# Routed experts of the first mixture: the expert's up weights as the stationary operand, x as the moving one

## The chip, the cores and the metric

One NeuronCore of a Trainium2 chip runs the whole program. The metric is the device time of one execution in microseconds (us). The engines are named as the profile names them: PE is TensorE (PEld its weight loads, PEq its sequencer), DVE is VectorE, ACT is ScalarE, POOL is GpSimd, and SP issues DMAs. A matmul takes a stationary operand, which is loaded first, and streams a moving operand past it.

## The reference

A stack of four blocks, each x = x + layernorm(block(layernorm(x))), on 4 x 1024 rows of 256: linear attention, a first mixture of experts, softmax attention, a second mixture of experts. What is changed lies in the routed experts of the first mixture, with H = 256, inner width I = 512, E = 8 experts and two experts for each row:

```
g = jnp.einsum('th,eih->tei', xt, wg)
u = jnp.einsum('th,eih->tei', xt, wu)
h = jax.nn.silu(g) * u
y = jnp.einsum('tei,ehi->teh', h, wd)
routed = jnp.einsum('te,teh->th', w, y)
```

The kernel computes this only for the two experts that a row was sent to.

## The kernel before, in words

The program runs stage after stage. Stage names head the tile names: `m0fs` is the shared expert of the first mixture, `m0fx` its routed experts, `sa` the softmax attention, `m1fx` the routed experts of the second mixture.

The rows of x were scattered by expert into 72 tiles of 128 rows (`SLOT_TILES`). `routed_experts` walks over the 72 tiles in straight-line code (no loop on the chip). All eight experts' weights lie in one SBUF tensor, `m0w_all`, and a tile's expert is a number that PE reads: once in eight tiles it loads a word (`find`), and shifts and masks the three bits of the tile out of it. A slice of the weights, `w.up(half, e, k, first, last)` or `w.down(half, e, k)`, is therefore at an address that depends on a register. Every matrix is kept as a high and a low 16-bit half, and a product is done three times (`three`): high by high, low by high, high by low. K is 256, so `KD` = 2 blocks; the inner width of 512 is `KF` = 4 blocks of 128.

For one tile i PE does, in its order: `gate_up(i)`, 6 products with a half of the turned x as stationary operand and 512 columns of the expert's weights moving; `turn_hidden(i - 1)`, 4 transposes of the inner rows of the tile before, into the PSUM bank `ht_ps`; `turn(i + 2)`, 2 transposes of x; `line_up(i)`, 6 more products of 512 columns; `find(i + 1)`; `down(i - 2)`, 12 products with the turned inner rows as stationary operand and 256 columns of the down weights moving.

ACT does `silu(i)` (the gate), `hidden_high(i - 1)` (PSUM `ht_ps` to the high half `ht`) and `high(i + 2)` (for x). DVE does `hidden_low(i - 1)`, `multiply(i)` (gate by linear part, into `hidden`), `low(i + 2)` and `finish(i - 2)` (scales y). SP loads the tiles of x, POOL scatters y with an indirect DMA. The order on each engine is written out by hand and semaphores hold them together. `lin_ps`, `xt_ps` and `y_ps` have two banks each, `gate_ps` one, `ht_ps` one.

The same function serves the second mixture, where the inner width is 192 and `WIDE` is true: gate and linear part are one product of 384 columns, the inner rows are 2 blocks of 96, and the code keeps the old order. The shared expert (`shared_expert`) already has its weights stationary: `up` there does 4 blocks of 6 products of 128 columns for the gate and as many for the linear part, and `hidden` comes out turned. Its weights' addresses are constants.

Of the kernel before, what the change touches and what calls it, by code (L numbers as in the profile page):

```python
# [8 lines left out]
ALU = mybir.AluOpType  # L9
ACT = mybir.ActivationFunctionType  # L10
AX = mybir.AxisListType

P = 128
# [3 lines left out]
KD = D // P  # L17
# [9 lines left out]
def ge(eng, sem, value):  # L27

    if not (isinstance(value, int) and value <= 0):
        eng.wait_ge(sem, value)  # L30
# [1633 lines left out]
def routed_experts(core, name, w, x_rows, y_rows, expert_of):  # L1664


    nc = core.nc
    F, KF, ROWS = w.F, w.KF, w.ROWS
    n = SLOT_TILES
    WIDE = 2 * F <= 512  # L1670
    ROWS_HELD = 8
    with Phase(nc, name) as ph:
        x_in = [ph.sb(f"x_in{j}", [P, ROW]) for j in range(ROWS_HELD)]
        xt = [[ph.sb(f"xt_{x}{j}", [P, KD, P], F16) for x in ("high", "low")] for j in range(2)]
        gate = [ph.sb(f"gate{j}", [P, F]) for j in range(2)]
        hidden = [ph.sb(f"hidden{j}", [P, F]) for j in range(2)]
        ht = [[ph.sb(f"ht_{x}{j}", [P, KF, P], F16) for x in ("high", "low")] for j in range(2)]
        y_sb = [ph.sb(f"y_sb{j}", [P, D]) for j in range(2)]
        xt_ps = [ph.ps() for j in range(2)]
        lin_ps = [ph.ps() for j in range(2)]  # L1680
        gate_ps = [lin_ps[j][:, F:2 * F] for j in range(2)] if WIDE else [ph.ps()] * 2
        ht_ps = ph.ps()
        y_ps = [ph.ps() for j in range(2)]
        s = {k: ph.sem(k) for k in ("x_turned", "xt_high", "xt_low", "gated", "lined", "silu_done",
                                    "hidden_done", "h_turned", "ht_high", "ht_low", "downed", "y_done")}
# [3 lines left out]
        def blocks(ap):  # L1689

            return ap.rearrange("p (k t) -> p k t", t=P)

        with ph.block() as block:
            @block.sync
            def _(sp):
                for i in range(n):
                    if i >= ROWS_HELD:
                        sp.wait_ge(y_stored[i % 2], ((i - ROWS_HELD) // 2 + 1) * 16)
                    sp.dma_start(x_in[i % ROWS_HELD][:, :], x_rows[i, :, :]).then_inc(x_loaded[i % ROWS_HELD], 16)
# [11 lines left out]
            @block.scalar  # L1711
            def _(act):
                def high(i, j):
                    act.wait_ge(s["x_turned"], i + 1)
                    ge(act, s["lined"], i - 1)
                    nc.scalar.activation(xt[j][0][:, :, :], blocks(xt_ps[j][:, 0:D]), ACT.Copy)\
                        .then_inc(s["xt_high"], 1)

                def silu(i, j):
                    act.wait_ge(s["lined" if WIDE else "gated"], i + 1)  # L1720
                    ge(act, s["hidden_done"], i - 1)
                    nc.scalar.activation(gate[j][:, :], gate_ps[j][:, 0:F], ACT.Silu, scale=1.0 / W_SCALE)\  # L1722
                        .then_inc(s["silu_done"], 1)

                def hidden_high(i, j):
                    act.wait_ge(s["h_turned"], i + 1)
                    ge(act, s["downed"], i - 1)
                    nc.scalar.activation(ht[j][0][0:ROWS, :, :], blocks(ht_ps[0:ROWS, 0:KF * P]), ACT.Copy)\  # L1728
                        .then_inc(s["ht_high"], 1)

                high(0, 0)
                high(1, 1)
                for i in range(n):
                    silu(i, i % 2)
                    if i >= 1:
                        hidden_high(i - 1, (i - 1) % 2)
                    if i + 2 < n:
                        high(i + 2, i % 2)
                hidden_high(n - 1, 1)

            @block.vector
            def _(dve):
                def low(i, j):
                    dve.wait_ge(s["xt_high"], i + 1)
                    ge(dve, s["lined"], i - 1)
                    nc.vector.tensor_tensor(xt[j][1][:, :, :], blocks(xt_ps[j][:, 0:D]), xt[j][0][:, :, :],  # L1746
                                            ALU.subtract).then_inc(s["xt_low"], 1)

                def multiply(i, j):
                    dve.wait_ge(s["lined"], i + 1)  # L1750
                    dve.wait_ge(s["silu_done"], i + 1)
                    ge(dve, s["h_turned"], i - 1)
                    nc.vector.scalar_tensor_tensor(out=hidden[j][:, :], in0=lin_ps[j][:, 0:F], scalar=H_SCALE / W_SCALE,
                                                   in1=gate[j][:, :], op0=ALU.mult, op1=ALU.mult)\
                        .then_inc(s["hidden_done"], 1)

                def hidden_low(i, j):
                    dve.wait_ge(s["ht_high"], i + 1)
                    ge(dve, s["downed"], i - 1)
                    nc.vector.tensor_tensor(ht[j][1][0:ROWS, :, :], blocks(ht_ps[0:ROWS, 0:KF * P]),  # L1760
                                            ht[j][0][0:ROWS, :, :], ALU.subtract).then_inc(s["ht_low"], 1)

                def finish(i, j):
                    dve.wait_ge(s["downed"], i + 1)
                    ge(dve, y_stored[j], i // 2 * 16)
                    dve.wait_ge(x_loaded[i % ROWS_HELD], i // ROWS_HELD * 16 + 16)
                    nc.vector.tensor_scalar(y_sb[j][:, :], y_ps[j][:, 0:D], x_in[i % ROWS_HELD][:, D + 1:D + 2],  # L1767
                                            1.0 / (H_SCALE * W_SCALE), ALU.mult, ALU.mult)\
                        .then_inc(s["y_done"], 1)

                low(0, 0)
                low(1, 1)
                for i in range(n):
                    if i >= 1:
                        hidden_low(i - 1, (i - 1) % 2)
                    multiply(i, i % 2)
                    if i + 2 < n:
                        low(i + 2, i % 2)
                    if i >= 2:
                        finish(i - 2, i % 2)  # L1780
                hidden_low(n - 1, 1)
                finish(n - 2, 0)
                finish(n - 1, 1)
                dve.wait_ge(s["y_done"], n)

            @block.tensor
            def _(pe):
# [20 lines left out]
                def three(out, left, right, stop_at):  # L1808

                    m = 0  # L1810
                    for k in range(stop_at):
                        for a, b in ((0, 0), (1, 0), (0, 1)):
                            m += 1
                            last = nc.tensor.matmul(out, left(a, k), right(b, k), start=(m == 1), stop=(m == 3 * stop_at))  # L1814
                    return last

                def gate_up(i, j, e):
                    pe.wait_ge(s["xt_low"], i + 1)
                    ge(pe, s["silu_done"], i)
                    three(gate_ps[j][:, 0:F], lambda a, k: xt[j][a][:, k, :],  # L1820
                          lambda b, k: w.up(b, e, k, F, 2 * F), KD).then_inc(s["gated"], 1)

                def line_up(i, j, e):
                    if WIDE:
                        pe.wait_ge(s["xt_low"], i + 1)
                    ge(pe, s["hidden_done"], i - 1)
                    cols = 2 * F if WIDE else F
                    three(lin_ps[j][:, 0:cols], lambda a, k: xt[j][a][:, k, :],
                          lambda b, k: w.up(b, e, k, 0, cols), KD).then_inc(s["lined"], 1)

                def turn_hidden(i, j):
                    pe.wait_ge(s["hidden_done"], i + 1)
                    ge(pe, s["ht_low"], i)
                    for k in range(KF):
                        last = nc.tensor.transpose(ht_ps[0:ROWS, k * P:(k + 1) * P],
                                                   hidden[j][:, k * ROWS:(k + 1) * ROWS], core.ident[:, :])
                    last.then_inc(s["h_turned"], 1)
# [10 lines left out]
                for i in range(n):  # L1848
                    j = i % 2
                    (line_up if WIDE else gate_up)(i, j, expert[i])  # L1850
                    if i >= 1:
                        turn_hidden(i - 1, 1 - j)
                    if i + 2 < n:
                        turn(i + 2, j)
                    if not WIDE:
                        line_up(i, j, expert[i])
                    if i + 1 < n:
                        find(i + 1)
                    if i >= 2:
                        down(i - 2, j, expert[i - 2])  # L1860
                turn_hidden(n - 1, 1)
                down(n - 2, 0, expert[n - 2])
                down(n - 1, 1, expert[n - 1])

# [382 lines left out]
```

## Time and profile before

| | |
|---|---|
| median of 3 runs | 2299.61 us (2297.47 to 2305.64) |
| profiled execution, its own time | 2299.72 us |
| its span, first to last instruction | 2298.3 us |
| mean granted TensorE clock over the span | 0.85 |
| stage `m0fx`, from its first product to its last tile | about 514 to 842 us |

The span is what the trace covers; some 1.4 us of the time lie around it. Register, branch, semaphore and DMA-issuing instructions are in the trace's count of instructions, but not in any engine's busy time.

### The profile page before, as it was taken

The numbers are of one execution on the slowest core, as the hardware profiler recorded it, in microseconds if no ns is written. First come the engines' busy times: TensorE is split into PE (matmuls) and PEld (weight loads), VectorE is DVE, ScalarE is ACT, GpSimd is POOL, SyncE is SP. The second block draws the span as 40 slices with busy tenths as digits, with TensorE's granted clock in tenths as the row PEclk, the third lists the DMA queues.
The fourth block names the chain that finished last, engine by engine and source line by source line (L and its number), as shares of the span: only waits on it lengthen the run. The fifth ranks groups of instructions, "written<-read, shape, count | busy, mean of one in ns | idle before, by whom it ended". The sixth has DMA issues, their size and how long they took to land. (4 is left out here: it accounts for less than half of the span.)

```text
span 2298.3 us, 42961 instructions
## 1 busy us (share of the span) xinstructions
PE 1814.3 (79%) x13224; PEld 1067.8 (46%) x13224; DVE 1545.7 (67%) x3137; ACT 1100.9 (48%) x2344; POOL 441.8 (19%) x537
## 2 busy tenths in 40 slices
PE   0988946999999963546999998999985954999960
PEld 0776735986666642331222221222213743987740
DVE  5674557764444437749999998999913447766648
ACT  0442323643333322432888887888880322654422
POOL 4000014541222223120000000000000010754443
PEclk9995557999999985765999999999996555999985
DMA  3700003541211114212111111111005000433435
GB/s 106 322 0 1 0 28 99 162 127 47 61 58 59 59 42 126 77 54 64 39 53 43 33 48 43 43 45 29 15 15 155 1 21 4 134 112 112 127 113 183
DMA packets 97004, 164.43 MB, mean 72 GB/s; under 512 B 17730, under 2 KB 71364, under 8 KB 96324
## 3 DMA queue, kind: packets, MB, share of 16 engines
q1 hardware_dynamic: 76612, 101.29, 15.1%
q0 software_dynamic: 20224, 60.97, 7.6%
q8 instruction: 97, 1.59, 0.3%
q14 instruction: 71, 0.58, 0.1%
HBM read 89.30 MB, written 72.63 MB: 70 GB/s over the span
## 5 line engine op out<-in xcount | busy, mean ns | idle before, releaser
L1258 DVE TENSOR_REDUCE sa_row_max<-psum 128x1 f32<-128x1024 f32 x512 | 599.9, 1218 | 60.3 <-PE psum L1115 54.1
L1235 ACT ACTIVATE sa_probs<-psum 128x512 f32<-128x512 f32 x1024 | 530.8, 602 | 99.1 <-PE psum L1170 93.4
L1115 PE MATMUL psum<-sa_k_max,sa_q_stack 48*128 48x512 f16 x1024 | 336.4, 405 | 41.2 <-DVE sa_row_max L1258 24.3
L1170 PE MATMUL psum<-sa_q_stack,sa_k_main 49*128 49x512 f16 x1024 | 307.7, 385 | 36.8 <-ACT sa_probs L1235 22.7
L1139 PE MATMUL psum<-sa_probs,sa_v_now 128*32 128x512 f32 x2048 | 275.7, 609 | 0.0
L1170 PEld LDWEIGHTS psum<-sa_q_stack,sa_k_main 49*128 49x128 f16 x1024 | 78.3, 94 | 354.1 <-ACT sa_probs L1235 306.1
L1814 PE MATMUL psum<-m0w_all,m0fx_xt_high 128*128 x576 | 195.7, 381 | 0.4 <-issue 0.4
L1001 POOL DMA_DIRECT2D o_scratch<-sa_o_sb x32 | 17.4, 543 | 676.2 <-ACT sa_o_sb L1220 676.2
L1760 DVE TENSOR_TENSOR m0fx_ht_low<-psum,m0fx_ht_high 128x512 f16<-128x512 f32 x72 | 49.8, 692 | 136.4 <-ACT m0fx_ht_high L1728 136.4
L1115 PEld LDWEIGHTS psum<-sa_k_max,sa_q_stack 48*128 48x128 f16 x1024 | 73.7, 94 | 137.0 <-DVE sa_row_max L1258 116.7
L1705 POOL DMA_INDIRECT y_rows<-m0fx_y_sb,m0fx_x_in x72 | 69.1, 959 | 278.3 <-DVE m0fx_y_sb L1767 278.3
L1722 ACT ACTIVATE m0fx_gate<-psum 128x512 f32<-128x512 f32 x72 | 43.0, 598 | 154.7 <-PE psum L1814 154.7
L1814 PE MATMUL psum<-m0w_all,m0fx_xt_low 128*128 x288 | 109.9, 382 | 0.0
L1814 PE MATMUL psum<-m0w_all,m0fx_ht_high 128*128 x576 | 106.1, 273 | 0.2 <-DVE m0fx_ht_low L1760 0.2
L1630 PE MATMUL psum<-m0fs_xt_high,m0s_all 128*128 128x128 f16 x1024 | 91.3, 222 | 0.5 <-DVE m0fs_xt_low L1564 0.5
L1630 PE MATMUL psum<-m0fs_xt_low,m0s_all 128*128 128x128 f16 x512 | 89.4, 222 | 0.0
L1705 POOL DMA_INDIRECT y_rows<-m1fx_y_sb,m1fx_x_in x72 | 69.1, 959 | 101.9 <-DVE m1fx_y_sb L1767 101.9
L1495 POOL DMA_INDIRECT x_rows<-m0fs_x_in,m_slots x64 | 74.8, 1168 | 46.7 <-ACT m0fs_x_in L1515 33.8
L1814 PE MATMUL psum<-m1w_all,m1fx_xt_high 128*128 x288 | 83.1, 329 | 0.5 <-DVE m1fx_xt_low L1746 0.5
L1630 PEld LDWEIGHTS psum<-m0fs_xt_high,m0s_all 128*128 128x128 f16 x1024 | 81.4, 99 | 1.6 <-DVE m0fs_xt_low L1564 0.9
L1814 PEld LDWEIGHTS psum<-m0w_all,m0fx_xt_high 128*128 128x128 f16 x576 | 56.7, 98 | 53.6 <-issue 2.2
L896 PE MATMUL psum<-ident,m0g_xhat 128*128 128x128 f32 x64 | 17.0, 380 | 80.8 <-DVE m0g_xhat L834 80.8
(367 smaller groups left out, 4147.7 us busy)
## 6 DMA issues: line engine op xcount, KB each, us to landing
x_rows<-la_blank SPq DMA_DIRECT2D x2, 9288.0 KB, 35.8
sa_q_stack<-q_scratch SPq DMA_DIRECT2D x192, 64.0 KB, 2.4
m0fx_x_in<-x_rows SPq DMA_DIRECT2D x72, 129.0 KB, 2.0
m1fx_x_in<-x_rows SPq DMA_DIRECT2D x72, 129.0 KB, 2.2
m0fs_stage<-in_up SPq DMA_DIRECT2D x16, 512.0 KB, 4.1
m0g_got<-y_rows POOLq DMA_DIRECT2D x16, 512.0 KB, 4.8
o_scratch<-sa_o_sb POOLq DMA_DIRECT2D x32, 256.0 KB, 2.5
an_o_in<-o_scratch SPq DMA_DIRECT2D x32, 256.0 KB, 3.3
```

The source lines that it names most:

```text
L1001: pool.dma_start(o_dram[b, h, kv, :, :], o_sb[kv % 2][:, :]).then_inc(s[f"o_out{kv % 2}"], 16)
L1115: nc.tensor.matmul(mx_ps[m % 2][:, half * 512:(half + 1) * 512], q_stack[h][side:side + ROWS, head, qt * P:(qt + 1) * P], k_max[side:side ...
L1139: last = nc.tensor.matmul(o_ps[32 * g:32 * g + 32, :], v_now[:, kt, kv, :], probs[(4 * step + g) % 8][:, :], start=(kt == 0), stop=(kt == ...
L1170: nc.tensor.matmul(st_ps[bank_of(h, n)][:, :], k_main[rows, kv, kt * P:(kt + 1) * P], q_stack[h][rows, kv * GROUPS + g, :], start=True, st ...
L1235: nc.scalar.activation(probs[n % 8][:, :], st_ps[bank_of(h, n)][:, :], ACT.Exp, scale=0.25 / (QK_SCALE * QK_SCALE))\
L1258: nc.vector.tensor_reduce(row_max[h][:, m % QT, m // QT:m // QT + 1], mx_ps[m % 2][:, :], AX.X, ALU.max).then_inc(s["maxed"], 1)
L1495: pool.indirect_dma_start(flat_rows, bass.IndirectOffsetOnAxis(ap=r.slots[:, i, c:c + 1], axis=0), x_in[i % UNROLL][:, c, :], None)\
L1630: last = nc.tensor.matmul(out, left(a, k), right(b, k), start=(m == 1), stop=(m == 3 * blocks))
L1705: pool.indirect_dma_start(y_rows, bass.IndirectOffsetOnAxis(ap=x_in[i % ROWS_HELD][:, D:D + 1].bitcast(I32), axis=0), y_sb[i % 2][:, :], N ...
L1722: nc.scalar.activation(gate[j][:, :], gate_ps[j][:, 0:F], ACT.Silu, scale=1.0 / W_SCALE)\
L1760: nc.vector.tensor_tensor(ht[j][1][0:ROWS, :, :], blocks(ht_ps[0:ROWS, 0:KF * P]), ht[j][0][0:ROWS, :, :], ALU.subtract).then_inc(s["ht_lo ...
L1814: last = nc.tensor.matmul(out, left(a, k), right(b, k), start=(m == 1), stop=(m == 3 * stop_at))
```

## The change

For the not-`WIDE` case (the first mixture alone) the operands of the up products change places. A new `turned_up` does, for each of the 4 blocks of 128 inner columns, 6 products whose stationary operand is a 128x128 slice of the expert's up weights and whose moving operand is a half of the turned x (128 columns). `gate_up` and `line_up` call it. The inner rows come out with the inner index on the partitions, so `turn_hidden` and its bank `ht_ps` go, and `hidden_high` and `hidden_low` read `hidden` in SBUF.

```
-        ht_ps = ph.ps()
+        ht_ps = ph.ps() if WIDE else None
...
-                    act.wait_ge(s["h_turned"], i + 1)
+                    act.wait_ge(s["h_turned" if WIDE else "hidden_done"], i + 1)
...
+                    source = blocks(ht_ps[0:ROWS, 0:KF * P]) if WIDE else blocks(hidden[j][:, :])
+                    nc.scalar.activation(ht[j][0][0:ROWS, :, :], source, ACT.Copy).then_inc(s["ht_high"], 1)
...
-                    ge(dve, s["h_turned"], i - 1)
+                    ge(dve, s["h_turned" if WIDE else "ht_low"], i - 1)
...
+                    source = blocks(ht_ps[0:ROWS, 0:KF * P]) if WIDE else blocks(hidden[j][:, :])
+                    nc.vector.tensor_tensor(ht[j][1][0:ROWS, :, :], source, ht[j][0][0:ROWS, :, :], ALU.subtract)\
+                        .then_inc(s["ht_low"], 1)
...
+                def turned_up(out, j, e, column):
+
+                    for f in range(KF):
+                        at = column + f * P
+                        last = three(out[:, f * P:(f + 1) * P], lambda a, k: w.up(a, e, k, at, at + P),
+                                     lambda b, k: xt[j][b][:, k, :], KD)
+                    return last
+
                 def gate_up(i, j, e):
                     pe.wait_ge(s["xt_low"], i + 1)
                     ge(pe, s["silu_done"], i)
-                    three(gate_ps[j][:, 0:F], lambda a, k: xt[j][a][:, k, :],
-                          lambda b, k: w.up(b, e, k, F, 2 * F), KD).then_inc(s["gated"], 1)
+                    turned_up(gate_ps[j], j, e, F).then_inc(s["gated"], 1)
...
+                    if not WIDE:
+                        turned_up(lin_ps[j], j, e, 0).then_inc(s["lined"], 1)
+                        return
...
-                    if i >= 1:
+                    if i >= 1 and WIDE:
                         turn_hidden(i - 1, 1 - j)
...
-                turn_hidden(n - 1, 1)
+                if WIDE:
+                    turn_hidden(n - 1, 1)
```

## Rows read from the trace of the kernel before

**Rows 1.** The page: the span, and busy time of each engine.
```profile
span 2298.3 us, 42961 instructions
PE 1814.3 (79%) x13224; PEld 1067.8 (46%) x13224; DVE 1545.7 (67%) x3137; ACT 1100.9 (48%) x2344; POOL 441.8 (19%) x537
```

**Rows 2.** Windows: busy us (x instructions) by engine, PEclk, DMA share, GB/s.
```profile
430.00:460.00 30.00, 30.00 (x447) 28.98 (x445) 22.95 (x44) 17.92 (x35) 18.17 (x22) 1.00 0.55 158
600.00:650.00 50.00, 50.00 (x331) 33.39 (x330) 24.05 (x45) 16.16 (x33) 10.56 (x11) 1.00 0.20 59
1085.00:1400.00 315.00, 299.35 (x2044) 71.64 (x2044) 295.71 (x252) 272.69 (x527) 11.01 (x22) 1.00 0.15 42
```

**Rows 3.** Timeline of PE, one tile of `m0fx`: start us, us, what.
```profile
600.65 0.60 PE L1835 MATMUL psum<-ident,m0fx_hidden 128*128 128x128 f32 x4
601.09 0.38 PE L1804 MATMUL psum<-ident,m0fx_x_in 128*128 128x128 f32 x2
601.31 0.38 PE L1814 MATMUL psum<-m0w_all,m0fx_xt_high 128*128 x1
...
602.60 0.27 PE L1814 MATMUL psum<-m0w_all,m0fx_ht_high 128*128 x1
...
603.91 0.38 PE L1814 MATMUL psum<-m0w_all,m0fx_xt_high 128*128 x1
...
605.21 0.27 PE L1835 MATMUL psum<-ident,m0fx_hidden 128*128 128x128 f32 x1
```

**Rows 4.** Waits, 514 to 842 us: us in total, times, longest.
```profile
ACT m0fx_gate L1722 <- PE psum L1814: 154.7, 72, 3.2
...
PEld psum L1814 <- issue: 2.5, 7, 0.8
...
PE psum L1814 <- issue: 0.4, 1, 0.4
```

**Rows 5.** Groups of ACT and DVE, 514 to 842 us: busy us, mean ns.
```profile
L1760 DVE TENSOR_TENSOR m0fx_ht_low<-psum,m0fx_ht_high 128x512 f16<-128x512 f32 x72 | 49.8, 692 | 136.4 <-ACT m0fx_ht_high L1728 136.4
...
L1728 ACT ACTIVATE m0fx_ht_high<-psum 128x512 f16<-128x512 f32 x72 | 42.6, 591 | 2.4 <-PE psum L1835 2.4
```

**Rows 6.** Timeline of PE, one tile of the shared expert `m0fs`.
```profile
440.96 0.39 PE L1620 MATMUL psum<-ident,m0fs_x_in 128*128 128x128 f32 x2
441.19 0.27 PE L1630 MATMUL psum<-m0s_all,m0fs_ht_high 128*128 128x256 f16 x1
...
442.50 0.28 PE L1630 MATMUL psum<-m0fs_xt_high,m0s_all 128*128 128x128 f16 x2
...
445.18 0.39 PE L1620 MATMUL psum<-ident,m0fs_x_in 128*128 128x128 f32 x2
```

**Rows 7.** Groups of the shared expert, 372 to 505 us.
```profile
L1630 PEld LDWEIGHTS psum<-m0fs_xt_high,m0s_all 128*128 128x128 f16 x1011 | 79.9, 99 | 0.7
...
L1578 DVE TENSOR_TENSOR m0fs_ht_low<-m0fs_hidden,m0fs_ht_high 128x512 f16<-128x512 f32 x31 | 22.6, 729 | 11.7 <-ACT m0fs_ht_high L1526 11.7
...
L1526 ACT ACTIVATE m0fs_ht_high<-m0fs_hidden 128x512 f16<-128x512 f32 x31 | 19.5, 630 | 32.8 <-DVE m0fs_hidden L1571 32.8
```

**Rows 8.** Timeline of weight loads in `m1fx`, from two idle stretches on.
```profile
2080.76 0.10 PEld L1814 LDWEIGHTS psum<-m1w_all,m1fx_ht_high 96*128 96x128 f16 x1 [0.18 <-issue]
...
2081.22 0.10 PEld L1814 LDWEIGHTS psum<-m1w_all,m1fx_ht_high 96*128 96x128 f16 x1
2081.46 0.10 PEld L1814 LDWEIGHTS psum<-m1w_all,m1fx_xt_high 128*128 128x128 f16 x1
...
2115.05 0.10 PEld L1814 LDWEIGHTS psum<-m1w_all,m1fx_ht_high 96*128 96x128 f16 x1
...
2115.50 0.10 PEld L1814 LDWEIGHTS psum<-m1w_all,m1fx_ht_high 96*128 96x128 f16 x1
2115.80 0.10 PEld L1814 LDWEIGHTS psum<-m1w_all,m1fx_xt_high 128*128 128x128 f16 x1 [0.21 <-issue]
```

**Rows 9.** Waits of weight loads, 2066 to 2215 us: us in total, times, longest.
```profile
PEld psum L1814 <- issue: 4.3, 17, 0.6
```

More of the change, by code:

```diff
@@ L1725, in hidden_high @@
                 def hidden_high(i, j):
-                    act.wait_ge(s["h_turned"], i + 1)
+                    act.wait_ge(s["h_turned" if WIDE else "hidden_done"], i + 1)
                     ge(act, s["downed"], i - 1)
-                    nc.scalar.activation(ht[j][0][0:ROWS, :, :], blocks(ht_ps[0:ROWS, 0:KF * P]), ACT.Copy)\
-                        .then_inc(s["ht_high"], 1)
+                    source = blocks(ht_ps[0:ROWS, 0:KF * P]) if WIDE else blocks(hidden[j][:, :])
+                    nc.scalar.activation(ht[j][0][0:ROWS, :, :], source, ACT.Copy).then_inc(s["ht_high"], 1)
                 high(0, 0)
@@ L1759, in hidden_low @@
                     ge(dve, s["downed"], i - 1)
-                    nc.vector.tensor_tensor(ht[j][1][0:ROWS, :, :], blocks(ht_ps[0:ROWS, 0:KF * P]),
-                                            ht[j][0][0:ROWS, :, :], ALU.subtract).then_inc(s["ht_low"], 1)
+                    source = blocks(ht_ps[0:ROWS, 0:KF * P]) if WIDE else blocks(hidden[j][:, :])
+                    nc.vector.tensor_tensor(ht[j][1][0:ROWS, :, :], source, ht[j][0][0:ROWS, :, :], ALU.subtract)\
+                        .then_inc(s["ht_low"], 1)
                 def finish(i, j):
```

## The prediction

> **What bounds the kernel now.** I read the page first: PE has the largest busy share, but in stages of different kinds [rows 1]. So I took the stage that the change touches, in the windows: from 600 to 650 us PE is busy without a break, at a granted clock of 1.00, which is its 2.4 GHz level, while DVE is busy 24 of 50 us, ACT 16 and the DMA engines a fifth [rows 2]. The waits say the same from the other side: ACT waits 154.7 us for PE's up products, 72 times, and PE's own entries are "issue", 0.4 us for products and 2.5 us for weight loads, in 328 us [rows 4]. PE waits for no engine here; a tile takes as long as PE's products take to stream.
>
> The timeline of one tile gives the parts [rows 3]: 4 transposes of the inner rows from 600.65 to 601.09 (0.44 us), 2 of x to 601.31 (0.22), 6 up products of 512 columns to 602.60 (1.29), 12 down products to 603.91 (1.31), 6 up products to 605.21 (1.30). Period 4.56 us; 72 of them make 328 us, which is the stage.
>
> **What goes.** The 4 transposes, 0.44 us of PE per tile, and with them a chain PE, ACT, DVE that was already a tile behind and that nobody waited for. `hidden_high` and `hidden_low` read SBUF instead of PSUM: in the shared expert the same two operations from SBUF take 630 and 729 ns [rows 7] against 591 and 692 here [rows 5]. That is 0.04 us per tile on engines that idle half of the time or more [rows 2], so I cost it at nothing; without that cover it would be 72 x 0.04 = 3 us on each. The changed waits (`hidden_high` on `hidden_done`, `multiply` on `ht_low`) come earlier than the old ones or stand behind DVE's own work; behind `hidden_high` ACT has `high(i + 2)`, which waits for `line_up(i)` anyway. SP and POOL keep their instructions.
>
> **What the array gains.** The up products become 48 of 128 columns, as in the shared expert, where 48 such products run from 442.50 to 445.18: 2.68 us, 56 ns each, at clock 1.00 [rows 6, 2]. Before it is 1.29 + 1.30 = 2.59. The shared expert's tile has exactly the work that the changed tile will have on the array (48 products of 128 columns, 12 of 256, 2 transposes) and takes 445.18 - 440.96 = 4.22 us [rows 6]. If the array went on setting the pace, the tile would go from 4.56 to 4.22 us: 72 x 0.34 = 24 us less.
>
> **What the sequencer gets.** The shared expert's weights are at fixed addresses; the routed ones are not. The page's total of 42,961 instructions is 10,495 more than the engines' counts add up to [rows 1]: the register, branch, semaphore and DMA-issuing ones. Each slice of the expert's weights needs its address worked out in a register, on PE's sequencer, ahead of the product that uses it. Today a tile has 4 different slices in `gate_up`, 4 in `line_up` (2 halves x 2 blocks of K each) and 8 in `down`: 16. Changed, the slices are cut by the 4 blocks of columns too: 16 + 16 + 8 = 40. (Of the three products of a block, two share a slice; I take it that its address is worked out once.)
>
> What does one address cost? While the sequencer is ahead of the array, nothing shows, which is the case in all of `m0fx` [rows 4]. It shows in the second mixture, whose tiles are short: there weight loads stand idle on "issue" 17 times, 4.3 us in all [rows 9]. After two of these stretches the sequencer has no lead, so loads start as it delivers them [rows 8]. From the first load of `down` to the first of the next up product are 4 address steps (3 further slices of `down`, 1 of the up weights), 2 waits and the expert's extraction: 2081.46 - 2080.76 = 0.70 us, and 2115.80 - 2115.05 = 0.75 us. The down part alone, 3 address steps, takes 0.46 and 0.45 us, which the array may be setting itself (4 starts at its 0.11 us); so an address is at most 0.15 us. If, at the other end, a wait or an extraction costs as much as an address, it is 0.70 / 7 = 0.10 us. I take the middle, 0.125, since the last gap alone, one address with the two waits and the extraction (0.24 and 0.30 us), shows that these others are not free; they then cost 0.72 - 4 x 0.125 = 0.22 us for three, 0.073 each.
>
> **The sum.** A changed tile has 40 addresses and some 9 other steps (2 waits each in `gate_up`, `turn` and `down`, 1 in `line_up`, 2 for the extraction): 40 x 0.125 + 9 x 0.073 = 5.66 us on the sequencer, against 4.22 us on the array. Before, it is 16 x 0.125 + 11 x 0.073 = 2.80 against 4.56 (two more waits, in `turn_hidden`), which is why it hides. The sequencer takes over as the bound: period 5.66 us, 1.10 more, x 72 = 79 us. On the profiled execution's 2299.7 us, which is within 0.2 us of the median, that makes 2379 us. The ends: at 0.10 us for every step 49 x 0.10 = 4.90, +24 us, 2324; at 0.15 for addresses and (0.72 - 0.60) / 3 = 0.04 for the rest 6.36, +130 us, 2429.
>
> The last tile's four transposes and the wait for them go from the stage's end, under 1 us, left out. Nothing else runs beside the stage that the longer time could hide behind, so it goes to the end in full.
>
> **Rivals.**
> (a) *Faster.* Address steps are cheap enough to stay hidden, and the array gains its 24 us: 2276. For it: the array rows are solid [rows 6], and `m0fx` shows no price at all today [rows 4]. It decides at 40 a + 0.66 = 4.56, an address at 0.097 us: below that the change gains, and in full below (4.22 - 0.66) / 40 = 0.089. Against it: in [rows 8] even equal shares give 0.10. Near the point the time would not move.
> (b) *The shared slice is worked out twice*, since the low half's comes between its two uses: 48 + 8 = 56 addresses, 56 x 0.125 + 0.66 = 7.66 us, +223 us, 2523. Nothing in the rows excludes it; in `down` the two uses stand side by side.
> (c) *Weight loads bound.* 48 loads of 99 ns [rows 7] that no longer hide behind 56 ns products: 4.75 + 1.31 + 0.22 = 6.28 us, +124, 2424. Against it: the shared expert streams 128-column products at 56 ns with loads of 99 ns beside them [rows 6, 7]. The Trainium skill's page "TensorE: Matmul & The Clock Gate" (Back-to-back issue gap) has a rule that speaks against this change in the same way: a stream of load and product pairs keeps about 81 ns per product at 128 columns. By it the tile would be 48 x 0.081 + 1.53 = 5.42 us, an estimate, and the time 2362; this trace's 56 ns does not bear it out.
> (d) *The clock falls*, since the array would be fed 4.22 of 5.66 us. At the 1.2 GHz level the array's 4.22 us become 8.4, +279 us, 2579. Against it: from 1085 to 1400 us PE idles 16 of 315 us and is granted 1.00 throughout [rows 2], and here no gap would be longer than the time of one address; an array that slow would also be busy all the time again, so it would hardly last.
>
> **How the numbers follow.** My forecast (the sequencer bounds, slices shared) gets 0.85, (a) 0.08 with a quarter of it at the point where nothing moves, (b) 0.04, (c) 0.02, (d) 0.01. The time is that of the forecast, 2379. The range is 2330 to 2430: the forecast's bounds without the sliver near 2324, where each wait would cost as much as an address; it takes in (c) and leaves out (a), (b) and (d), 13 in 100, and some 3 in 100 of the forecast. A change under 0.5% (11.5 us) could not be told from none: same is 0.03, faster 0.06, slower 0.91.
>
> **What would show it.** In the profile after: no L1835 in `m0fx`; the stage's period 5.66 us, so about 62 x 50 / 5.66 = 548 products per 50 us against 331 now [rows 2]; gaps between starts of up products of 0.12 us wherever a new slice begins, where the shared expert has 0.056; idle weight loads put down to "issue", many hundreds of times against 7 now [rows 4]; ACT and DVE unchanged in busy time and still waiting for PE; granted clock 1.00; all other stages as they were. The step that I trust least is the price of an address: a period of 4.2 us without "issue" means (a), 7.7 us means (b), loads back to back without gaps mean (c), and a clock below 1.00 in the stage means (d).

## The result, and the profile after

The changed kernel takes 2386.8 us (median of 9 runs, 2383.59 to 2393.25) against 2298.54 us (10 runs, 2292.59 to 2307.71): a ratio of 1.0384, 95% interval 1.0366 to 1.0401, 88 us more. Forecast were 2379 us and a range of 2330 to 2430.

The page of the kernel after: the span, the engines' busy time, and the queue that brings instructions from memory (packets, MB, share).

```profile
span 2389.0 us, 49226 instructions
...
PE 1897.1 (79%) x15528; PEld 1177.0 (49%) x15528; DVE 1545.8 (65%) x3137; ACT 1103.0 (46%) x2344; POOL 442.0 (19%) x537
...
q8 instruction: 122, 2.00, 0.4%
```

PE is 83 us busier than in [rows 1], although its array has less to do, while DVE, ACT and POOL differ by 2.1 us at most. The span is 90.7 us longer. The instructions that are in no engine's count have gone from 10,495 to 12,152.

Where the time lies is seen in windows that cut the program at the stage's first up product and after its last product. First the kernel before, in its own bounds.

```profile
514.00:843.60 329.60, 329.41 (x2155) 218.44 (x2156) 157.20 (x286) 105.14 (x214) 67.71 (x71) 0.99 0.18 55
843.60:2298.30 1454.70, 1113.14 (x7831) 530.71 (x7829) 1062.93 (x1957) 806.74 (x1716) 250.39 (x327) 0.83 0.23 67
```

The same two stretches of the kernel after, and between them two windows inside the stage.

```profile
513.70:937.10 423.40, 416.98 (x4459) 331.39 (x4460) 157.45 (x286) 107.40 (x215) 67.79 (x71) 0.99 0.15 44
937.10:2389.00 1451.90, 1108.27 (x7831) 526.97 (x7829) 1062.48 (x1957) 806.59 (x1716) 250.41 (x327) 0.84 0.23 67
...
600.00:650.00 50.00, 49.25 (x532) 39.05 (x531) 18.00 (x33) 13.12 (x26) 8.63 (x9) 1.00 0.16 47
650.00:700.00 50.00, 48.62 (x521) 38.54 (x520) 19.02 (x36) 12.39 (x25) 7.67 (x8) 1.00 0.16 47
```

The stage takes 423.4 us instead of 329.6, and everything behind it 1451.9 instead of 1454.7. So the whole loss is in the stage, which is 93.8 us longer; what lies behind it is 2.8 us shorter. Divided by 72, a tile takes 5.88 us on average; before it was 4.58. The granted clock in the stage stays at its 2.4 GHz level (0.99 over all of it, as before, and 1.00 in the two windows inside it), and DVE and ACT have the busy time they had. PE is busy 98.5% of the stage; that PE is nevertheless not held up by its array shows only in the starts.

Timeline of PE in the kernel after, one tile from `down`'s first product (597.74) to the next `down` (604.16). It is one of the eight tiles in which PE also loads the word of the experts, and longer than the others for it.

```profile
597.74 0.28 PE L1815 MATMUL psum<-m0w_all,m0fx_ht_high 128*128 x1
...
598.95 0.27 PE L1815 MATMUL psum<-m0w_all,m0fx_ht_high 128*128 x1
599.07 0.35 PE L1815 MATMUL psum<-m0fx_xt_high,m0w_all 128*128 128x128 f16 x2
599.26 0.22 PE L1815 MATMUL psum<-m0fx_xt_low,m0w_all 128*128 128x128 f16 x1
599.32 0.35 PE L1815 MATMUL psum<-m0fx_xt_high,m0w_all 128*128 128x128 f16 x2
599.51 0.22 PE L1815 MATMUL psum<-m0fx_xt_low,m0w_all 128*128 128x128 f16 x1
599.59 0.35 PE L1815 MATMUL psum<-m0fx_xt_high,m0w_all 128*128 128x128 f16 x2
...
602.50 0.51 PE L1815 MATMUL psum<-m0fx_xt_high,m0w_all 128*128 128x128 f16 x2
602.84 0.22 PE L1815 MATMUL psum<-m0fx_xt_low,m0w_all 128*128 128x128 f16 x1
...
604.16 0.28 PE L1815 MATMUL psum<-m0w_all,m0fx_ht_high 128*128 x1 [0.60 <-issue]
```

Three products that use two slices start every 0.25 to 0.27 us (599.07, 599.32, 599.59). The array does three of them in 0.17 us where addresses are fixed (16 groups in 2.68 us, [rows 6]). The products that open a new slice start at 599.07, 599.20 (the second of the x2: 0.35 - 0.22 us later) and 599.32, 0.12 to 0.13 us apart, and the one that uses a slice again, `xt_low` at 599.26, falls in between. So the price is for each new slice, about 0.125 us. A product's modelled duration is 0.22 us, longer than the step, so the busy times run into one another and hide it.

Waits in the kernel after, 514 to 920 us: in total, times, longest.

```profile
ACT m0fx_gate L1722 <- PE psum L1815: 219.2, 70, 3.8
...
PEld psum L1815 <- issue: 16.1, 59, 0.9
...
PE psum L1815 <- issue: 5.5, 10, 0.7
```

ACT waits for PE still longer than in [rows 4]. Nothing but "issue" holds up PE, and only 69 times; the other steps of the sequencer lie under the busy time.

### The profile page after: what moved, and what is told of

Same layout as the page of the kernel before. It is cut to its first block and busy times, and to the rows that moved or that the text cites. A ratio compares the mean times of both kernels' runs of the same rounds, so it can differ in the third digit from the quotient of the medians.

```text
span 2389.0 us, 49226 instructions
## 1 busy us (share of the span) xinstructions
PE 1897.1 (79%) x15528; PEld 1177.0 (49%) x15528; DVE 1545.8 (65%) x3137; ACT 1103.0 (46%) x2344; POOL 442.0 (19%) x537
## 5 line engine op out<-in xcount | busy, mean ns | idle before, releaser
L1815 PE MATMUL psum<-m0fx_xt_high,m0w_all 128*128 128x128 f16 x2304 | 306.3, 227 | 1.5 <-issue 0.6
L1815 PEld LDWEIGHTS psum<-m0fx_xt_high,m0w_all 128*128 x2304 | 221.1, 96 | 68.4 <-issue 10.8
L1815 PE MATMUL psum<-m0fx_xt_low,m0w_all 128*128 128x128 f16 x1152 | 252.3, 220 | 0.0
L1761 DVE TENSOR_TENSOR m0fx_ht_low<-m0fx_hidden,m0fx_ht_high 128x512 f16<-128x512 f32 x72 | 49.9, 693 | 196.6 <-ACT m0fx_ht_high L1729 196.6
L1815 PEld LDWEIGHTS psum<-m0fx_xt_low,m0w_all 128*128 x1152 | 114.1, 99 | 0.0
```

The source lines that it names most:

```text
L1761: nc.vector.tensor_tensor(ht[j][1][0:ROWS, :, :], source, ht[j][0][0:ROWS, :, :], ALU.subtract)\
```

## The experiments

The theory: each distinct slice at a register-dependent address costs one instruction of some 0.125 us on PE's sequencer, and 40 of them no longer hide behind a tile's 4.2 us on the array. The rivals: the short products with weights as stationary operand are themselves slow, through their weight loads or through the new order of operands (c); the shared slice counts twice (b).

### Fixed addresses for the up products

All up products use expert 0's weights; the output is then that of expert 0's up weights with the routed expert's down weights.

```
-  last = three(out[:, f * P:(f + 1) * P], lambda a, k: w.up(a, e, k, at, at + P),
+  last = three(out[:, f * P:(f + 1) * P], lambda a, k: w.up(a, 0, k, at, at + P),
```

> The changed kernel with expert 0's weights in every up product, so that 32 of a tile's 40 addresses are constants; the up part of the result is that of the wrong expert. Address theory (register instructions on PE's sequencer set the pace): 8 addresses are left, the array takes over, the tile falls from 5.88 us to the 4.22 us of the shared expert, and the time to 2298.5 - 72 x 0.33 = about 2275 us, below the kernel before. Load theory (128x128 weight loads no longer hide behind 56 ns products in this stage): same loads, same products, so still about 2387 us.

Measured: 2270.71 us (4 runs, 2266.48 to 2271.87), a ratio of 0.9878 to the kernel before (0.9849 to 0.9906). Its windows, 50 us of the stage and the whole stage:

```profile
600.00:650.00 50.00, 50.00 (x735) 48.00 (x733) 24.66 (x47) 17.97 (x36) 11.50 (x12) 1.00 0.22 63
...
511.60:817.70 306.10, 305.53 (x4460) 293.59 (x4460) 151.15 (x286) 107.20 (x215) 68.00 (x71) 0.99 0.21 61
```

The same 4,460 products with the same weight loads take 306.1 us instead of 423.4, 4.25 us per tile. Weight loads and the order of operands set no bound at 5.88 us: (c) falls. The page counts 46,922 instructions, 2,304 = 72 x 32 fewer than after: one instruction for each of the 32 up slices of a tile, and none for the second use of one.

### Short products with the old order of operands

The kernel before, x stationary, the transposes kept; each up product of 512 moving columns is cut in four of 128. Nothing is left out.

```
+  def cut_up(out, j, e, column):
+      for f in range(KF):
+          at = column + f * P
+          last = three(out[:, f * P:(f + 1) * P], lambda a, k: xt[j][a][:, k, :],
+                       lambda b, k: w.up(b, e, k, at, at + P), KD)
+      return last
...
+      cut_up(gate_ps[j], j, e, F).then_inc(s["gated"], 1)      (and so in line_up)
```

> The kernel before (x stationary, weights moving, inner rows transposed), with each 512-column product cut into four of 128 columns; nothing left out. Address theory: 40 addresses as in the changed kernel, and the two waits of the transposes on top, so a tile of about 6.0 us and 2298.5 + 72 x 1.45 = about 2400 us, although nothing is turned. Turned-operand theory (what costs is a stationary operand at an address in a register): moving operands are as cheap as before, the array sets the pace with 48 x 0.056 + 1.31 + 0.66 = 4.65 us, and the time is about 2306 us.

Measured: 2404.92 us (one run). Timeline of PE in this kernel, up products:

```profile
602.20 0.35 PE L1814 MATMUL psum<-m0w_all,m0fx_xt_high 128*128 x2
602.39 0.22 PE L1814 MATMUL psum<-m0w_all,m0fx_xt_low 128*128 x1
602.45 0.35 PE L1814 MATMUL psum<-m0w_all,m0fx_xt_high 128*128 x2
```

Its window over the whole stage:

```profile
514.20:948.00 433.80, 426.65 (x4748) 355.32 (x4748) 157.40 (x286) 108.40 (x214) 67.79 (x71) 1.00 0.15 43
```

The groups of three start 0.25 us apart here too. The address is paid for wherever it stands, as stationary or as moving operand; what costs is the number of slices, not the change of places. The kernel is 18 us slower than the changed one. Of these 10.4 us lie in the stage (433.80 against 423.40), 0.14 us per tile; what it has there beyond the changed one are the 4 transposes and the 2 waits with them. The other 8 us of this single run lie outside the stage and within the spread of the runs.

### A further slice for the third product

The changed kernel, but the third product of each block reads a slice 32 columns further, so that it needs an address of its own (its values are then other weights).

```
-  last = three(out[:, f * P:(f + 1) * P], lambda a, k: w.up(a, e, k, at, at + P),
...
+      nc.tensor.matmul(out_f, w.up(0, e, k, at, at + P), xt[j][0][:, k, :], start=(k == 0), stop=False)
+      nc.tensor.matmul(out_f, w.up(1, e, k, at, at + P), xt[j][0][:, k, :], start=False, stop=False)
+      last = nc.tensor.matmul(out_f, w.up(0, e, k, at + 32, at + 32 + P), xt[j][1][:, k, :],
...
```

> The changed kernel, in which the third product of each block takes a slice 32 columns further on, so that it has an address of its own: 56 addresses in place of 40, with products and loads as they were; the third product's data are the wrong ones. Address theory: 16 x 0.124 us more per tile, 7.86 us, and 2387 + 72 x 1.98 = about 2530 us. Load theory: unchanged, about 2387 us.

Measured: 2532.58 us (one run), 50,378 instructions, 1,152 = 72 x 16 more than after. Its timeline:

```profile
600.41 0.23 PE L1824 MATMUL psum<-m0fx_xt_high,m0w_all 128*128 128x128 f16 x1
600.54 0.23 PE L1825 MATMUL psum<-m0fx_xt_high,m0w_all 128*128 128x128 f16 x1
600.66 0.23 PE L1826 MATMUL psum<-m0fx_xt_low,m0w_all 128*128 128x128 f16 x1
600.78 0.23 PE L1824 MATMUL psum<-m0fx_xt_high,m0w_all 128*128 128x128 f16 x1
```

Its windows, 50 us of the stage and the whole stage:

```profile
600.00:650.00 50.00, 49.15 (x390) 36.96 (x389) 13.88 (x25) 10.12 (x20) 5.76 (x6) 0.97 0.12 36
...
511.90:1084.10 572.20, 563.83 (x4460) 421.26 (x4460) 157.55 (x286) 107.44 (x215) 67.81 (x71) 0.99 0.11 33
```

Now every product starts 0.12 us after the last, third ones included. This is what rival (b) would have looked like, and 2532.58 is near its 2523; the changed kernel does not do it. The 145.8 us more are 0.127 us for each added address; in the stage alone it is 148.8 us, 0.129 for each. The granted clock does not stay at 1.00 here: it is 0.97 from 600 to 650 us, although PE is busy for 98% of them. What that costs was not tried apart; it is not what spaces the starts, since new slices start 0.12 us apart in the changed kernel too, at a clock of 1.00.

### One block of four at fixed addresses

The changed kernel with expert 0 in one of the four column blocks (whose values are then expert 0's): 32 addresses per tile instead of 40.

```
+  last = three(..., lambda a, k: w.up(a, 0 if f == 0 else e, k, at, at + P),
```

> The changed kernel with expert 0's weights in one of the four column blocks, so that 32 of 40 addresses are left; that block's result is the wrong expert's. Address theory: 8 x 0.124 us less per tile, 4.89 us, still above the array's 4.22, and 2387 - 72 x 0.99 = about 2316 us. Load theory: about 2387 us.

Measured: 2318.81 us (one run). Windows:

```profile
600.00:650.00 50.00, 49.22 (x636) 43.62 (x635) 21.31 (x40) 15.25 (x31) 10.47 (x11) 1.00 0.19 55
...
512.60:865.90 353.30, 347.45 (x4460) 308.04 (x4460) 152.27 (x286) 107.62 (x215) 67.83 (x71) 0.99 0.18 53
```

68.0 us less than the changed kernel, 0.118 us for each address left out (0.122 in the stage alone); still slower than before. From 32 to 56 addresses the time rises by (2532.58 - 2318.81) / (72 x 24) = 0.124 us per address, the stage by (572.20 - 353.30) / (72 x 24) = 0.127.

### Fixed addresses in the kernel before

The kernel before with expert 0 in all products of `m0fx` (all routed rows get expert 0's weights): the 16 addresses of a tile go.

```
-  lambda b, k: w.up(b, e, k, F, 2 * F)     (and so in line_up and down)
+  lambda b, k: w.up(b, e if WIDE else 0, k, F, 2 * F)
```

> The kernel before with expert 0's weights in all products of the first mixture's routed experts, so that no address there needs a register instruction; the result is the wrong expert's. Address theory: the 16 addresses of a tile took 2.8 us of the sequencer beside 4.55 us of products, so taking them away changes nothing: 2298 us within 0.3%. If addresses had cost the array time already, the tile would get shorter and the kernel faster.

Measured: 2297.11 us (10 runs, 2291.14 to 2301.65), ratio 0.9989 (0.997 to 1.0008). The page counts 41,674 instructions, 1,287 fewer than [rows 1]: 1,152 = 72 x 16 for the addresses and 135 with which PE took a tile's expert out of its word. The window at 600 us:

```profile
600.00:650.00 50.00, 50.00 (x332) 33.29 (x330) 24.17 (x44) 16.16 (x33) 10.55 (x11) 1.00 0.20 59
```

PE does 332 products in 50 us for 331 with the addresses [rows 2], and the time does not move: 16 addresses were free because the array had 4.56 us of work over them. So the price of an address could not be read from this stage before the change; the prediction had to take it from another.

### Addresses worked out in pairs

If the instructions are the bound, fewer instructions for the same addresses give the array's gain back. Ahead of each column block the changed kernel asks for its four addresses one after the other; the build then can put two of a tile's 32 up addresses into one register instruction, 16 for 32. Nothing is left out.

```
   at = column + f * P
+  for k in range(KD):
+      for a in range(2):
+          nc.tensor.lower_ap(w.up(a, e, k, at, at + P), for_matmul_weights=True)
   last = three(...)
```

> The changed kernel, in which the four addresses of a column block are worked out together ahead of its six products, two in one register instruction; nothing left out. If the price of an address is that of a register instruction whatever it holds (instruction theory), 16 instructions take the place of 32 in the up products: with some 0.15 us for one that holds two, a tile has 16 x 0.15 + 8 x 0.124 + 0.66 + 0.2 = about 4.3 us on the sequencer, next to the array's 4.22, and the time is about 2280 us. If the price is that of the arithmetic (arithmetic theory), nothing changes: about 2387 us. Load theory: about 2387 us too.

Measured: 2268.15 us (4 runs, 2266.04 to 2274.37), a ratio of 0.9872 to the kernel before (0.9838 to 0.9907). The page has 48,146 instructions, 1,080 = 72 x 15 fewer than after: per tile 16 register instructions for addresses fewer, and one other instruction more. Timeline of PE in this kernel:

```profile
602.39 0.28 PE L1815 MATMUL psum<-m0fx_xt_high,m0w_all 128*128 128x128 f16 x2
602.50 0.22 PE L1815 MATMUL psum<-m0fx_xt_low,m0w_all 128*128 128x128 f16 x1
602.56 0.28 PE L1815 MATMUL psum<-m0fx_xt_high,m0w_all 128*128 128x128 f16 x2
...
602.73 0.28 PE L1815 MATMUL psum<-m0fx_xt_high,m0w_all 128*128 128x128 f16 x2
```

Its windows and its waits (514 to 800 us):

```profile
600.00:650.00 50.00, 49.99 (x734) 47.81 (x732) 25.27 (x48) 17.71 (x36) 10.65 (x12) 1.00 0.22 64
```
```profile
PEld psum L1815 <- issue: 1.9, 8, 0.3
```

Groups of three start 0.17 us apart, the array's own 56 ns per product, at true register addresses; 734 products in 50 us are the 735 of the kernel with fixed addresses. This version beats both kernels, the one before by 30.6 us. Fifteen instructions of 0.125 us would be 1.88 us per tile, more than the 5.88 - 4.22 = 1.66 by which the sequencer was behind. That the addresses are also asked for ahead of the block may help; it was not tried apart.

### Pairs for the down products too

The kernel above with the same two loops ahead of `down`'s products (4 x 2 slices); nothing is left out. `down` also serves the second mixture, so its 4 slices there are paired as well.

```
+  for k in range(KF):
+      for b in range(2):
+          nc.tensor.lower_ap(w.down(b, e, k))
```

> As the kernel with paired addresses in the up products, and the eight addresses of the down products paired too; nothing left out. Instruction theory: 20 x 0.15 + 0.66 + 0.2 = 3.9 us per tile on the sequencer, under the array's 4.22, so the array sets the pace as with a constant expert: about 2271 us, 1.2% below the kernel before. Arithmetic theory: about 2387 us.

Measured: 2273.98 us (6 runs, 2265.92 to 2279.78), ratio 0.9882 (0.9855 to 0.991); 47,714 instructions, 432 = 72 x 4 + 72 x 2 fewer again. No gain over pairs for the up products alone: with the array as the bound in `m0fx`, sequencer time saved is worth nothing there, and the pairs in the second mixture bring nothing that shows either. The intervals overlap, so a loss isn't shown either.

## Why the prediction was right

*The bound.* Right. PE set the stage's pace before; fixed addresses there change nothing (0.9989), as the sum with 2.80 us under 4.56 had it.

*What the array gains.* Right: 4.22 us was read from the shared expert, 4.25 us is the mean tile of the stage with fixed addresses, 4.22 (62 x 50 / 734) that of the paired kernel. Rival (a)'s 2276 us compares with 2270.71 and 2268.15; the stage gives 329.6 - 306.1 = 23.5 us of that against the 24 worked out, the remaining few us lie behind the stage and are as large as the spread of the runs. The change's idea is sound; the sequencer takes the gain and more.

*Forty addresses at 0.125 us.* Right in count and in price. The counts of instructions give exactly one for each distinct slice. The price, bounded to 0.10 to 0.15 from a stage with other widths, comes out as 0.25 us for two in the timeline, and as 0.118 us from 32 to 40 addresses, 0.127 from 40 to 56 and 0.124 over both. The bounds were read from rows; that the value lies in the very middle of them is luck.

*The other steps.* Here the sum was mis-sized. A mean tile took 5.88 us instead of 5.66, and the stage lost 93.8 us where the sum had 79. The time came out only 8 us from the forecast because the stages behind were 2.8 us shorter and the profiled execution, 2390.4 us, was slower than the median: that nearness is luck too. The trace also holds the register and semaphore instructions that no view lists. Taken from the start of each to the start of the next, they fill the stage. The 2,880 = 72 x 40 instructions for addresses have a median of 0.124 us but a mean of 0.132, since 338 of them took more than 0.14: 5.27 us per tile, for 5.00 in the sum. Waits and extraction have some five instructions of their own per tile, not nine, at 0.11 us each: 0.54 us, for 0.66. One part was left out of the sum: in eight tiles of the stage PE loads the word of the experts, and such a tile takes 604.16 - 597.74 = 6.42 us, with 0.60 us of "issue" ahead of `down`. The 64 others take (423.4 - 8 x 6.42) / 64 = 5.81 us; the word is worth some 0.07 us per tile, or 5 us in all. Why those 338 take longer (602.50 to 602.84, 0.34 us where such a pair takes 0.19) stays open. The queue of instructions brings 2.00 instead of 1.59 MB; whether the sequencer waits for its instructions there was not tried.

*What it would show.* Mostly right: no L1835 in the stage, 532 and 521 products in 50 us for the 548 forecast, clock 1.00, ACT and DVE unchanged, the other stages as they were. Wrong was "many hundreds" of idle stretches put to "issue": there are 59 of loads and 10 of products, 21.6 us. The product's modelled 0.22 us spans the 0.12 us step, so the profile books a PE that waits for addresses as busy.

*Rivals.* (a) would hold with addresses hidden, as the paired kernel shows. (b) is excluded by the counts and by the run with 56 addresses. (c) is excluded by fixed addresses at the same loads and by 56 ns per product in the paired kernel; the rule on back-to-back products in the Trainium skill's "TensorE: Matmul & The Clock Gate" (Back-to-back issue gap), some 81 ns, does not hold for this stream. (d): the clock stayed at 1.00 in both 50 us windows of the changed kernel; only with 56 addresses did it fall in the midst of the stage, to 0.97 from 600 to 650 us.

## What to carry to other kernels

Where an operand's address depends on a register, count the distinct slices per tile and put some 0.125 us for each, and 0.11 for each wait with an instruction of its own, beside the array's time for the tile; cutting products into smaller ones multiplies the slices even if the array gains. Have neighbouring addresses worked out together before giving such a change up: here it turned 3.8% slower into 1.3% faster. A PE that is 98% busy may still be held by its sequencer: compare the starts of its products with those of the same shapes elsewhere in the trace.

## Not expected of the hardware

The busy share is the least telling row here: 416.98 us of 423.40 busy, of which the array needs 72 x 4.22 = 304. An address costs the same for the stationary and for the moving operand (0.25 us for two in both timelines). And the loading of one word into PE's registers, once in eight tiles, shows as a stop of 0.60 us in the tile above.
